# Energy steps on one core: each product back to the features as three records of 192 columns in parts of high and low bits

**Profile.** One profiled execution on the slowest core, in us unless ns is written; L12 is line 12 of the kernel. 1 busy time (PEld: TensorE's weight loads), 2 busy tenths in 40 slices (PEclk: granted clock), 3 DMA queues, 4 the chain that ended last, 5 costly groups with the idle time before them and its releaser, 6 DMA issues. The chain is left out here.

```text
span 1991.7 us, 34314 instructions
## 1 busy us (share of the span) xinstructions
PE 1812.9 (91%) x11814; PEld 1413.8 (71%) x11814; DVE 894.6 (45%) x2274; ACT 866.4 (43%) x2320; POOL 138.3 (7%) x238
## 2 busy tenths in 40 slices
PE   6676795899996999999999999999999999999498
PEld 5543463499985686878686868786878787777477
DVE  3353696611225535362635354535453535354511
ACT  2121551211123737373737373737374746465010
POOL 1000000135430000000000000000000000000000
PEclk8787897899997999999999999999999999999677
DMA  4100112889950000000000000000000000000421
GB/s 151 55 21 23 43 43 53 205 220 243 248 164 1 1 1 0 1 0 1 0 1 0 0 0 0 0 0 0 0 0 0 1 0 1 0 0 0 96 71 32
DMA packets 59858, 83.71 MB, mean 42 GB/s; under 512 B 7150, under 2 KB 43622, under 8 KB 59638
## 3 DMA queue, kind: packets, MB, share of 16 engines
q1 hardware_dynamic: 56118, 75.31, 14.2%
q0 software_dynamic: 3648, 7.48, 1.4%
HBM read 75.66 MB, written 7.11 MB: 42 GB/s over the span
## 5 line engine op out<-in xcount | busy, mean ns | idle before, releaser
L1592 ACT ACTIVATE en_prob<-ps,en_neg_max 128x256 f32<-128x256 f32 x576 | 265.0, 473 | 167.3 <-DVE en_neg_max L1676 167.3
L1501 PE MATMUL ps<-en_wr,en_big 128*128 128x192 f32 x1728 | 289.2, 328 | 0.0
L1501 PEld LDWEIGHTS ps<-en_wr,en_big 128*128 128x128 f32 x1728 | 279.9, 190 | 9.2 <-issue 9.2
L1676 DVE TENSOR_REDUCE en_neg_max<-ps 128x2 f32<-128x512 f32 x288 | 185.5, 686 | 211.0 <-PE ps L1466 211.0
L1432 PE MATMUL ps<-en_g_hi,en_w_s 128*128 128x512 f32 (+1 forms) x792 | 213.1, 378 | 11.7 <-ACT en_g_hi L1563 10.8
L1684 DVE TENSOR_SCALAR en_prob<-en_prob,en_row_sum 128x256 f32<-128x256 f32 x576 | 177.5, 351 | 22.2
L1466 PE MATMUL ps<-en_k,en_q 64*128 64x256 f32 x1152 | 171.6, 403 | 3.6 <-ACT en_prob L1592 2.6
L1617 ACT COPY en_probT<-ps 128x512 f32<-128x512 f32 x288 | 158.4, 619 | 0.0
L1563 ACT ACTIVATE en_g_hi<-ps,en_ln 128x256 fp32r<-128x256 f32 x75 | 39.6, 561 | 271.4 <-PE ps L1418 251.1
L1491 PE MATMUL ps<-en_prob,en_qn 128*64 128x256 f32 x1152 | 156.2, 392 | 0.0
L1466 PEld LDWEIGHTS ps<-en_k,en_q 64*128 64x128 f32 x1152 | 102.6, 186 | 70.1 <-issue 45.8
(11 more groups left out here) (321 smaller groups left out, 2332.2 us busy)
## 6 DMA issues: line engine op xcount, KB each, us to landing
moe_w_room<-in_moe_w_gu SPq DMA_DIRECT2D x27, 696.0 KB, 5.0
sw_w<-in_sw_w SPq DMA_DIRECT2D x16, 576.0 KB, 4.3
en_big<-in_moe_w_d SPq DMA_DIRECT2D x27, 336.0 KB
moe_w_gu<-in_moe_w_gu SPq DMA_DIRECT2D x9, 696.0 KB, 6.0
patches<-in_patches SPq DMA_DIRECT2D x4, 1024.0 KB, 7.2
mb_c_all<-c_rows SPq DMA_DIRECT2D x16, 256.0 KB, 3.2
moe_w_room<-in_moe_w_d SPq DMA_DIRECT2D x9, 336.0 KB
y_of_pair<-tok_zeros SPq DMA_DIRECT2D x1, 2688.0 KB
```

The source lines that it names most:

```text
L1501: return pe.matmul(ps[:, 2 + t, 0:D], lhsT=src[:, c, t * P:(t + 1) * P], rhs=wr[:, lot, c, :], start=start, stop=stop)
L1592: last = act.activation(prob[u][:, i, :], ps[:, 2 + r, i * SEQ:(i + 1) * SEQ], ACT.Exp, bias=neg_max[:, u, i:i + 1], accum_out=row_sum[:, ...
L1676: dve.tensor_reduce(neg_max[:, (2 * w + r) % 6, :], ps[:, 2 + r, :].rearrange("p (i m) -> p i m", i=TB), axis=AX.X, op=ALU.max, negate=Tru ...
```

**Old kernel.**

- time, median of 3 runs: 1992.9 us (1992.79 to 1993.19)
- time of the profiled execution, its span: 1993.42 us, 1991.7 us
- TensorE matmul busy: 1812.9 us (91%), 11814 records
- TensorE weight load busy: 1413.8 us (71%)
- VectorE busy: 894.6 us (45%)
- ScalarE busy: 866.4 us (43%)
- products back to the features (L1501), matmul: 289.2 us, 1728 records

**Task.**

```python
def _energy(g, wq, wk, xi):                       # 12 heads of 64, M = 768
    q = jnp.einsum('hyd,bnd->bhny', wq, g)
    k = jnp.einsum('hyd,bnd->bhny', wk, g)
    logits = BETA * jnp.einsum('bhmy,bhny->bhmn', k, q)
    e_att = -(1.0 / BETA) * jnp.sum(logsumexp(logits, axis=2))
    hid = jnp.einsum('md,bnd->bnm', xi, g)
    e_hn = -0.5 * jnp.sum(jnp.square(jax.nn.relu(hid)))
    return e_att + e_hn
def step(x, _):                                   # 12 times
    g = _layer_norm(x, ln_gamma, ln_beta)
    return (x - ALPHA * jax.grad(_energy)(g, wq, wk, xi), None)
```

**Modification.** The three sources of the back products are held as two fp32r tiles, a high part and the remainder, and so are the weights. A product becomes three: high times high, high times low, low times high, of 192 columns each, in the same PSUM columns. ScalarE writes the high parts of dq and of relu(hid), VectorE that of dk; VectorE also writes all three low parts, from PSUM and the high part, and dq_ready and dk_ready come with the low parts. A bank that held a chunk of relu(hid) is free once its low part is out. The weights are split once, ahead of the first step. Buffers are moved so that all fits.

```diff
@@ TensorE
+                        if ITEMS[held_before(p)][0] == "mem":
+                            pe.wait_ge(mem_lo_ready, n * EC + ITEMS[held_before(p)][1] + 1)
-                    def back(t, lot, src, c, start=False, stop=False):
-                        return pe.matmul(ps[:, 2 + t, 0:D], lhsT=src[:, c, t * P:(t + 1) * P], rhs=wr[:, lot, c, :],
-                                         start=start, stop=stop)
+                    def back(t, lot, c, start=False, stop=False):
+                        at = slice(t * P, (t + 1) * P)
+                        for part in range(2):
+                            pe.matmul(ps[:, 2 + t, 0:D], lhsT=src_hi[:, lot, c, at], rhs=wr_s[:, lot, c, part, :],
+                                      start=(start and part == 0), stop=False)
+                        return pe.matmul(ps[:, 2 + t, 0:D], lhsT=src_lo[:, lot, c, at], rhs=wr_s[:, lot, c, 0, :],
+                                         start=False, stop=stop)
...
                         if t == 0:
-                            pe.wait_ge(item_out, n * NITEMS + NITEMS)
+                            pe.wait_ge(wr_lo_ready, 3)
+                            pe.wait_ge(mem_lo_ready, n * EC + EC)
@@ ScalarE
+                act.wait_ge(wr_in, 3 * 16)
+                for lot in range(3):
+                    act.copy(wr_s[:, lot, :, 0, :], wr[:, lot, :, :]).then_inc(wr_hi_ready, 1)
...
-                            last = act.activation(memT[:, c, :], bank, ACT.Relu)
+                            last = act.activation(src_hi[:, 2, c, :], bank, ACT.Relu)
...
-                            act.mul(dqT[:, c, :], ps[:, OUT_Q, :], 1.0 / BETA).then_inc(dq_ready, 1)
+                            act.mul(src_hi[:, 0, c, :], ps[:, OUT_Q, :], 1.0 / BETA).then_inc(dq_hi_ready, 1)
@@ VectorE
+                for lot in range(3):
+                    dve.wait_ge(wr_hi_ready, lot + 1)
+                    dve.tensor_tensor(wr_s[:, lot, :, 1, :], wr[:, lot, :, :], wr_s[:, lot, :, 0, :].bitcast(fp32),
+                                      ALU.subtract).then_inc(wr_lo_ready, 1)
...
+                    def take_out(c):
+                        dve.wait_ge(pair_done, n * PAIRS + 2 * c + 2)
+                        dve.tensor_copy(src_hi[:, 1, c, :], ps[:, OUT_K, :])
+                        dve.wait_ge(dq_hi_ready, n * EC + c + 1)
+                        dve.scalar_tensor_tensor(out=src_lo[:, 0, c, :], in0=ps[:, OUT_Q, :], scalar=1.0 / BETA,
+                                                 in1=src_hi[:, 0, c, :].bitcast(fp32), op0=ALU.mult, op1=ALU.subtract).then_inc(dq_ready, 1)
+                        dve.drain()
+                        dve.tensor_tensor(src_lo[:, 1, c, :], ps[:, OUT_K, :], src_hi[:, 1, c, :].bitcast(fp32),
+                                          ALU.subtract).then_inc(dk_ready, 1)
+                    def mem_lo(c):
+                        p = ITEMS.index(("mem", c))
+                        dve.wait_ge(item_out, n * NITEMS + p + 1)
+                        dve.scalar_tensor_tensor(out=src_lo[:, 2, c, :], in0=ps[:, ITEM_BANK[p], :], scalar=0.0,
+                                                 in1=src_hi[:, 2, c, :].bitcast(fp32), op0=ALU.max, op1=ALU.subtract).then_inc(mem_lo_ready, 1)
...
-                            dve.wait_ge(pair_done, n * PAIRS + 2 * c + 2)
-                            dve.tensor_copy(dkT[:, c, :], ps[:, OUT_K, :]).then_inc(dk_ready, 1)
+                            take_out(slot // 2 - 2)
```

More of the change, by code:

```diff
@@ L1272 @@
 QK_BUFS = 3
+PROBS, PROB_TS = 6, 4
 ITEMS_OF = {-1: [("q", 0), ("k", 0), ("q", 1), ("k", 1), ("q_tok", 0), ("mem", 0), ("mem", 1), ("mem", 2)]}
@@ L1296, in __init__ @@
     def __init__(self, nc, ctx):
+        self.big_at = -(-nc.sbuf_base // 32) * 32
         self.big = ctx.enter_context(nc.sbuf_tensor("en_big", [P, 3 * EC * NT], fp32))
@@ L1300, in __init__ @@
         self.spare = self.big[:, DJ * 3 * EM:]
-        self.wr = ctx.enter_context(nc.sbuf_tensor("en_wr", [P, 3, EMC, D], fp32))
+        self.room = ctx.enter_context(nc.sbuf_tensor("en_room", [P, (PROBS + PROB_TS) * TB * SEQ], fp32))
+        self.wr = self.room[:, 0:3 * EMC * D].rearrange("p (k c d) -> p k c d", k=3, c=EMC)
         self.ln = ctx.enter_context(nc.sbuf_tensor("en_ln", [P, DJ, 2], fp32))
@@ L1353, in energy_stage @@
         g = sb("en_g", [P, 2, NT])
-        big, w_s, wr, ln = weights.big, weights.split, weights.wr, weights.ln
+        w_s, wr, ln = weights.split, weights.wr, weights.ln
+        wr_s = sb("en_wr_s", [P, 3, EMC, 2, D], f32r)
+        src_hi = nc.alloc_sbuf_tensor_at("en_src_hi", [P, 3, EC, NT], f32r, offset=weights.big_at)
+        src_lo = sb("en_src_lo", [P, 3, EC, NT], f32r)
         x = s.u
@@ L1360, in energy_stage @@
         kn = sb("en_kn", [P, 3, T, P])
-        dqT, dkT, memT = (big[:, i * EC * NT:(i + 1) * EC * NT].rearrange("p (c n) -> p c n", c=EC) for i in range(3))
         neg_max = sb("en_neg_max", [P, 6, TB])
         row_sum = sb("en_row_sum", [P, 6, TB])
-        prob = [sb(f"en_prob{i}", [P, TB, SEQ]) for i in range(6)]
-        probT = [sb(f"en_probT{i}", [P, TB, SEQ]) for i in range(4)]
+        in_room = [weights.room[:, i * TB * SEQ:(i + 1) * TB * SEQ].rearrange("p (i n) -> p i n", i=TB) for i in range(PROBS + PROB_TS)]
+        prob, probT = in_room[0:PROBS], in_room[PROBS:]
         ps = s.ps
@@ L1387, in energy_stage @@
         pair_done = sem("en_pair_done")
+        wr_hi_ready, wr_lo_ready = sem("en_wr_hi_ready"), sem("en_wr_lo_ready")
+        dq_hi_ready, mem_lo_ready = sem("en_dq_hi_ready"), sem("en_mem_lo_ready")
         dq_ready, dk_ready = sem("en_dq_ready"), sem("en_dk_ready")
@@ L1410, in _ @@
             def _(pe):
-                pe.wait_ge(wr_in, 3 * 16)
                 def transpose_y(h, n):
@@ L1511, in back_mem @@
                         for c in range(EMC):
-                            back(t, 2, memT, c, start=(c == 0))
+                            back(t, 2, c, start=(c == 0))
                     for h in range(2):
@@ L1549, in _ @@
                             pe.wait_ge(dq_ready, n * EC + c + 1)
-                            back(t, 0, dqT, c)
+                            back(t, 0, c)
                             pe.wait_ge(dk_ready, n * EC + c + 1)
-                            last = back(t, 1, dkT, c, stop=(c == EC - 1))
+                            last = back(t, 1, c, stop=(c == EC - 1))
                         last.then_inc(grad_product, 1)
@@ L1621, in _ @@
                     act.wait_ge(pair_done, n * PAIRS + PAIRS)
-                    act.mul(dqT[:, EC - 1, :], ps[:, OUT_Q, :], 1.0 / BETA).then_inc(dq_ready, 1)
+                    act.mul(src_hi[:, 0, EC - 1, :], ps[:, OUT_Q, :], 1.0 / BETA).then_inc(dq_hi_ready, 1)
                     g_parts(0, n + 1)
@@ L1665, in _ @@
                     g_parts(1, n)
+                    def take_out(c):
[12 more added lines that the diff above has]
+                                                 in1=src_hi[:, 2, c, :].bitcast(fp32), op0=ALU.max, op1=ALU.subtract).then_inc(mem_lo_ready, 1)
+                    for kind, c in ITEMS_OF[-1]:
+                        if kind == "mem":
+                            mem_lo(c)
                     for slot in range(SLOTS_W):
@@ L1669, in _ @@
                         if slot >= 4 and slot % 2 == 0:
-                            c = slot // 2 - 2
-                            dve.wait_ge(pair_done, n * PAIRS + 2 * c + 2)
-                            dve.tensor_copy(dkT[:, c, :], ps[:, OUT_K, :]).then_inc(dk_ready, 1)
+                            take_out(slot // 2 - 2)
                         if slot < PAIRS:
@@ L1685, in _ @@
                                 last.then_inc(prob_ready, 1)
-                    dve.wait_ge(pair_done, n * PAIRS + PAIRS)
-                    dve.tensor_copy(dkT[:, EC - 1, :], ps[:, OUT_K, :]).then_inc(dk_ready, 1)
+                        for kind, c in ITEMS_OF[slot]:
+                            if kind == "mem":
+                                mem_lo(c)
+                    take_out(EC - 1)
                     for t in range(T):
```

**Forecast.** The prediction took TensorE to bound the energy steps through the interval of its back products' records. It summed 1993 + 14 (records) + 12 (VectorE) + 3 (splitting the weights) = 2022 us, range 1955 to 2045.

**Effect.** The kernel now needs 2.6% more time.

The kernel after takes 2047.25 us (median, 2033.13 to 2048.54), the kernel before 1993.01 us in the same runs: a ratio of 1.0255 with a 95% interval of 1.0217 to 1.0293, or 54 us slower. The profiled execution was the shortest of them, 2033.13 us: the switch layer behind the steps ran at a higher clock in it (0.79 against 0.70 before), 124.0 us from the last update of x (1907.4 us) to the end of the span, against 139.1 us before. Up to that update the two profiled executions differ by 1907.4 - 1852.6 = 54.8 us.

The account below looks back on a forecast made before the run.

Parts of the forecast that it names:

- The records: Back products on TensorE: 216 records at 0.117 us, floored by the stationary load; 1.2 us a step more, 14 us in all.
- point of breaking even: Back products: 216 shorter records match the 24.1 us a step of 144 fp32 records at 0.111 us each.
- VectorE's work in series: VectorE's added operations ahead of the maxima and later release of relu chunks' banks: 1 us a step, 12 us in all.
- the delay of the maxima: Slot 8 on VectorE: two further operations delay the maxima, and with them the exponentials, by about 1 us, partly hidden.
- The weights' split: Splitting the weights once was to add about 3 us.
- The strongest way to the other side: Back products: load hides behind columns down to 0.09 us, a step saves 4.6 us, about 1953 us; chance of faster 0.23.
- a slower form of fp32r below 256 columns: Back products: fp32r under 256 columns needs more than one pass, time far above the range; called less likely, no separate chance.

**Why the prediction came out too low.**

The direction was right: slower. The size was not: 2022 us was predicted, 2047.25 us measured, 2 us above the end of the range. 29 us of loss had been summed up (14 for the records, 12 for VectorE, 3 for splitting the weights), and 54 us came. The main causes are two of nearly equal size: VectorE's low parts stand in the path of the maxima and hold banks, 23.5 us, and TensorE's longer loop is fetched anew in every step, 22 us. The first was put too low, the second was not in the sum.

**The records (right in kind, too large).** The prediction held that a one-pass record doesn't get shorter with its columns, because each record loads its own 128x128 stationary tile, and put the interval at 0.117 us, 1.2 us a step. The interval measured from the starts is 0.112 us: 3 x 0.112 = 0.337 us a product against 2 x 0.1635 = 0.327 us for fp32's two records, so the saving that the columns would have given isn't there. (The prediction's 0.167 us before was busy time over count, 2% above the interval from start to start; its point of breaking even, 0.111 us, is therefore 0.109 us.) With 128 instead of 192 columns the interval stayed at 0.112 us and the time at 2048.21 us, so columns don't set it. That the load does is likely and not shown, since no run made the stationary tile smaller. The Trainium skill, "TensorE: Matmul & The Clock Gate", section "LDWEIGHTS (loading the stationary operand)", gives a load as columns / 1.2 ns, which would be 107 ns for 128 columns (an estimate from the page). The interval of 112 ns lies near that, but the trace's own record of such a load lasts 192 ns and overlaps the next one. With every other cost taken away (TensorE's steps written out, the low parts left out) a step took 102.82 us instead of 102.19 us: 0.63 us, 7.6 us in 12 steps.

**VectorE's work in series (right in kind, too small).** Two further operations of 0.69 us come ahead of the maxima, delay the exponentials and with them the scores; and banks are held until a low part is out. The prediction estimated 1 us a step for both, 12 us in all. Between the kernels with and without the low parts, both with the steps written out, a step differs by 104.78 - 102.82 = 1.96 us, 23.5 us in 12 steps. The trace places it: 0.58 us ahead of slot 0, where the low part of a relu chunk holds its bank, 0.61 us in slots 12 and 13, with a wait for the low part of dk among it, and some 0.65 us at the scores of two slots. This term, put at 1 us and measured at 1.96 us a step, was mis-sized: the prediction worked out only the delay of the maxima, put no number on the relu chunks' banks and did not name what happens in the last two slots.

**The loop's program (not in the sum at all).** The step that failed is the sum itself: it counted what the added instructions do and not that they are in a loop. 72 products in 144 fp32 records became 216 records, each with its load, so TensorE's loop grew from 1499 to 1643 instructions a step. Before, it was not fetched again after the first step (no packet on TensorE's instruction queue from 714.7 to 1877.8 us); after, there are nine packets of 16 KB in each step, and a wait of 1.57 to 2.00 us without a releaser ahead of 11 of the 12 steps, 19.2 us in all. In three of the steps the clock falls from 2.4 to 1.2 GHz behind that wait and costs 1.5 us more. The Trainium skill, "Runtime: NRT & Kernel Launch", section "Instruction fetch mechanics", gives TensorE 128 KiB for 2048 instructions, refilled in blocks of 16 KiB, and says of a taken branch whose target isn't in the window that it "forces a DMA fetch of the target page before execution can continue"; the packets of 16 KB and the wait behind the branch agree. The section also speaks of a window of two pages, and there the measurement decides: a loop that took six packets to bring in stayed for 11 steps. Nor does the 2048 tell where the limit lies: the loop of 1643 instructions was fetched again, so which length still stays is open between 1499 and 1643. Writing TensorE's 12 steps out, with all work kept, removed the wait and brought 2047 us down to 2019.47 us; a step fell from 106.80 to 104.78 us, 2.02 us, or 22 us in 11 steps (the other 6 us of the medians aren't found in the steps; the switch layer behind them alone differs by more from trace to trace). The same edit in the kernel before gained nothing (1991.77 against 1992.38 us). And the kernel before with 144 waits that are long met added to each step of the loop, 1643 instructions too, got the wait in five steps and took 2000.8 us against 1991.19 us.

**The weights' split (right).** About 3 us was predicted. With TensorE's steps written out and without the low parts the first step took 107.79 us against 104.50 us, of which 0.63 us are the records: 2.7 us, from three subtractions on VectorE of 1.35 us each ahead of the first g.

**The sum.** 7.6 + 23.5 + 22 + 2.7 = 56 us, against 54 us measured. The gain that would have stood against them is missing because a record of 192 columns follows after 0.112 us and not after the 0.09 us that its columns alone would take. The strongest way to the other side, records of 0.09 us and 1953 us, is refuted by the measured 0.112 us, which 128 columns don't lower; a slower form of fp32r below 256 columns was not seen either. Without the refetched loop the kernel takes 2019.47 us, close to the predicted 2022 us, but that is partly luck: the records were put 6 us too high and VectorE's work 11.5 us too low.

**What to carry to other kernels.**

Before splitting a matmul into more and shorter records, take the interval of short records from the trace, start to start, and not from their columns: here 0.112 us at 192 and at 128 columns alike. Then count the instructions that are added to a hardware loop: look in the instruction queue's packets whether the loop is fetched again in each step, and if it is, write the loop out, which cost nothing in the kernel before, where it wasn't needed (1991.77 against 1992.38 us). And every operation that is put between a matmul's result and the release of its bank or the next reduction is priced by following the bank, slot by slot.

**What the runs showed of the hardware that had not been expected.**

- A loop of TensorE has a cliff: no fetch for 11 steps at 1499 instructions a step; a wait of some 1.8 us in every second step with 144 waits more, 1643 in all; and a wait in every step in the kernel after, with 1643 as well. So the count alone doesn't decide how often. A program that streams in with no branch back (88 packets) has no such wait in the steps.
- A wait of some 1.8 us on a TensorE that had been busy throughout was sometimes followed by half the clock for 3.4 us (once, in the kernel with 128 columns, for 6.8 us): 0.54 in the window from 1163 to 1166 us, 1.00 on either side. It isn't the only occasion: in the kernel before with the longer loop, two of four falls came some 6 us into a step that began without it, behind the usual waits of some 0.65 and 0.20 us for g. The kernel before has those waits and no fall.
- In the kernel without low parts, GpSimd's one fill of the low tile with zeros held VectorE up: four operations that take 1.25 us otherwise took 8.78 us beside it, so the first step began 7.5 us later, counted from the same operation. The timeline of that kernel, starts and lengths in us:

```profile
618.94 8.78 DVE L101 TENSOR_SCALAR en_y<-u,mv,rstd 128x192 f32<-128x192 f32 x4 [1.20 <-POOL rstd L109]
618.96 7.78 POOL L1413 MEMSET en_src_lo<- 128x9216 f32 x1
```
